# ScalarE writes minus the scaled values into z's PSUM columns, in place of a product with minus the identity

## The chip, the cores and the metric

One Trainium2 chip, one program on its 8 cores, no traffic between them: each core takes one sequence of the batch (2048 rows of 512 channels) and all of the weights. The metric is the device time in microseconds of the slowest core. Engines: PE is TensorE, DVE is VectorE, ACT is ScalarE, POOL is GpSimd, SP issues the DMAs.

## What is computed

The reference is one block: a layer norm, an attention with the delta rule, a layer norm and residual, then a linear layer on values rounded to 6 bits, again with a norm and residual. What matters here is the scan over time, for each of 16 heads of 32 channels:

```
q = l2norm(silu(conv(x @ Wq))) / sqrt(32);  k = l2norm(silu(conv(x @ Wk)));  v = silu(conv(x @ Wv))
err_t = (v_t - k_t S) * beta_t
S     = S + outer(k_t, err_t)
o_t   = q_t S
```

The kernel takes it in chunks of 32 steps. With S the state ahead of a chunk, z = k S - v (scaled by the norm of k), u = inverse * z is the chunk's errors, S grows by k^T u, and o = q S + p u.

## The kernel before, in words

**Tiles.** The 2048 rows of a core are 8 groups of 256 (`G`), each of 8 chunks of 32 steps (`NC`). A tile of the scan is 128 x 128: 4 rows of heads on the partitions, 4 on the columns (`q`).

**Bodies.** The program is a software pipeline. Body i does the front of group i (projections k, q, v, the gate g, beta, the convolution, the Gram products, the inverse of the triangular matrices), the scan of group i-1, the tail of group i-2 (norm of o, product with Wo, `y`) and the end of group i-3 (rounding, product with Wf, `f`). Each body has 24 slots, `3 * c + n`: for each chunk c of the scan its three steps. On TensorE they are `read_state` (n=0), `solve` (1) and `update` (2), L548 to L582; on ScalarE `move_z`, `move_u` and `move_state`, L741 to L752, each of which copies the PSUM result of the step to SBUF. The rest of a body's work hangs on the slots by tables written out by hand: `plan` on TensorE, `front_part`, `tail_part`, `last_part` on ScalarE and VectorE. Each engine works its list in order; semaphores alone tie the engines together.

**The scan's loop.** `read_state(g, c)` writes z into `z_ps`: one product of minus the identity with the chunk's scaled values `kv_tok` (L555), which opens the accumulation, and on top of it 16 products of 32 x 32 of the keys with the state (L545, helper `tiles`). Then 16 products q S go to `o_ps`. ScalarE copies z to `rhs` (L743), TensorE multiplies with the inverse into `u_ps` (`solve`), ScalarE copies that to `u_sb` (L747), TensorE adds k^T u to `state_ps`, which is never cleared (`update`), and ScalarE copies it to `state` (L751) for the next chunk. In the profile one fp32 product shows as two instructions. The product with minus the identity waits for `kscale_made` (GpSimd has made `kv_tok`) and `rhs_made` (the copy of the last z); the 16 products behind it wait for `state_made`.

**Around it.** In body i the first solve waits for `inv_t` of the group, the last thing that VectorE makes in body i-1. At slot 3 TensorE has nothing of `plan` between `read_state(1)` and `solve(1)`; slots 4 and 5 hold the projections q1 and v0, slots 6 to 9 `gram0` to `gram3`. `gram0` waits for `silu_made` of the second silu of q (the ACTIVATE that writes `kq`, L723, in slot 5 on ScalarE). ScalarE's slots 7 and 8 hold `divide_rows` (L824, 2 x 16 small activations), for whose result VectorE waits in slot 9. PSUM has 8 banks: 5 for `plan` (`bank0` to `bank4`), one `chain_ps` (z_ps and u_ps), one `state_ps`, one `o_ps`.

## Time and profile before

| what | value |
|---|---|
| median of 3 runs | 698.22 us (697.7 to 700.06) |
| profiled execution, its own time | 697.54 us |
| span of its slowest core (core 7) | 695.7 us; the others 689.4 to 694.6 |
| PE busy | 566.9 us, 81% of the span |
| DVE busy | 532.9 us, 77% |
| ACT busy | 334.4 us, 48% |
| POOL busy | 286.1 us, 41% |
| DMA | 30 GB/s on average |
| mean granted clock of TensorE, core 7 | 0.914 |

The profiled execution is 1.84 us longer than its span, and 0.68 us under the median of the runs. Busy shares are averages over stages with different limits: no engine's share says what ends a stage. The views below do: the chain of waits, followed back from the last instruction, and the timelines of TensorE and ScalarE, in which the number in square brackets is the idle time just ahead of an instruction and what ended it. A small copy by ScalarE of 128 x 128 takes 0.28 us; two that need not wait for each other start 0.17 us apart.

### The profile page before, as it was taken

The page shows a single profiled execution, that of the slowest core. Times are in us where ns is not written, and L with a number is a line of the kernel's source. Part 1 is how long each engine was busy: PE and PEld are TensorE (multiplying, and loading weights), DVE is VectorE, ACT ScalarE, POOL GpSimd, SP SyncE. Part 2 cuts the span into 40 slices and gives each one's busy share as a digit, 9 for nine tenths or more (in the row PEclk, how much of TensorE's full clock was granted, in tenths as well). Part 3 has the DMA queues.
Part 4 walks back from the last instruction along what each step waited for, and adds up shares of the span by engine and source line. Part 5 has one row for each costly group of instructions (what it writes and reads, how often), then busy time and mean ns, then how long its engine had stood idle before and what let it go on. Part 6 is the DMA issues. An engine that isn't in the chain of part 4 may idle for free.

```text
span 695.7 us, 32935 instructions; the slowest of 8 cores (689.4 to 695.7 us)
## 1 busy us (share of the span) xinstructions
PE 566.9 (81%) x14475; PEld 392.6 (56%) x14475; DVE 532.9 (77%) x1244; ACT 334.4 (48%) x987; POOL 286.1 (41%) x376
## 2 busy tenths in 40 slices
PE   1268357968699788998999899988998999689757
PEld 0145235756475666557756775576656755565323
DVE  0686996689897996899789988997899789842641
ACT  1257333752276538743774376447643763322221
POOL 4004603060956244643564356344634461531420
PEclk9979758988899789999999999999999999759887
DMA  6600000011000200002100110011002000110000
GB/s 180 217 1 2 7 25 2 4 34 64 2 4 5 63 3 4 4 4 63 35 4 3 47 51 4 3 55 44 3 4 64 5 4 3 63 35 3 31 31 31
DMA packets 10324, 21.05 MB, mean 30 GB/s; under 512 B 963, under 2 KB 963, under 8 KB 10182
## 3 DMA queue, kind: packets, MB, share of 16 engines
q1 hardware_dynamic: 10182, 18.95, 8.5%
q8 instruction: 115, 1.88, 1.1%
q14 instruction: 27, 0.22, 0.1%
HBM read 14.75 MB, written 4.19 MB: 27 GB/s over the span
## 4 chain that ended last, share of the span: by engine, by line
DVE 47%; PE 25%; issue 13%; ACT 11%; POOL 3%; DMA 1%; SPq 0%; POOLq 0%; ACTq 0%; DVEq 0%
DVE outer L1112 13%; DVE inv L1116 12%; ACT z_q L824 6%; PE bank L498 6%; DVE acc L1025 6%; PE bank L499 4%; PE bank L500 4%; PE chain_ps L545 3%; PE bank L533 3%; DVE inv L1096 2%; DVE inv_t L1122 2%; PE o_ps L545 2%; DVE v_tok L1089 1%; DVE k_tok L1082 1%; DVE w_part L977 1%
## 5 line engine op out<-in xcount | busy, mean ns | idle before, releaser
L1025 DVE SCALAR_TENSOR_TENSOR acc<-raw,params,acc 128x256 f32<-128x256 f32 x288 | 123.0, 485 | 15.0 <-ACT acc L712 14.5
L1112 DVE TENSOR_TENSOR outer<-inv 128x30 f32<-128x30 f32 (+14 forms) x240 | 88.6, 369 | 6.8
L1116 DVE TENSOR_TENSOR inv<-inv,outer 128x30 f32<-128x30 f32 (+14 forms) x240 | 87.2, 363 | 8.0
L591 PE MATMUL bank<-w_o,o_gated 128*128 128x512 f32 x128 | 65.7, 640 | 4.1 <-issue 4.1
L747 ACT ACTIVATE u_sb<-chain_ps 128x128 f32<-128x128 f32 x64 | 18.1, 283 | 102.3 <-PE chain_ps L545 102.2
L611 PE MATMUL bank<-w_f,late_rows 128*128 128x512 f32 x128 | 64.6, 633 | 0.0
L1441 POOL TENSOR_TENSOR o_rstd<-o_var,minus_half 128x16 f32<-128x16 f32 x16 | 48.4, 3033 | 27.2 <-DVE o_var L1138 27.2
L533 PE MATMUL bank<-kq 32*32 32x64 f32 x2048 | 55.2, 220 | 3.8 <-issue 3.5
L1413 POOL TENSOR_TENSOR kv_tok<-v_tok,k_norm 128x1024 f32<-128x1024 f32 x8 | 15.3, 1911 | 96.1 <-issue 96.1
L545 PE MATMUL chain_ps<-rhs,inv_t 32*32 32x32 f32 x2048 | 31.7, 199 | 26.5 <-DVE inv_t L1127 23.4
L751 ACT ACTIVATE state<-state_ps 128x128 f32<-128x128 f32 x64 | 17.6, 276 | 68.9 <-PE state_ps L545 68.7
L545 PEld LDWEIGHTS chain_ps<-rhs,inv_t 32*32 32x32 f32 x2048 | 24.6, 112 | 45.6 <-issue 45.4
L743 ACT ACTIVATE rhs<-chain_ps 128x128 f32<-128x128 f32 x64 | 17.9, 280 | 67.2 <-PE chain_ps L545 67.0
L533 PEld LDWEIGHTS bank<-kq 32*32 32x32 f32 x2048 | 35.1, 104 | 26.2 <-issue 25.5
L712 ACT ACTIVATE acc<-bank,params 128x256 f32<-128x256 f32 x96 | 49.7, 582 | 0.0
L824 ACT ACTIVATE z_q<-z_q,inv_scale 128x32 f32<-128x32 f32 x224 | 49.3, 327 | 0.0
L498 PE MATMUL bank<-x_hi,w_k_hi 128*128 128x256 f16 x128 | 39.7, 310 | 9.9 <-DVE x_lo L1032 8.1
L1427 POOL TENSOR_TENSOR neg_b_gram<-neg_b_gram,mask_rows 128x256 f32<-128x256 f32 x32 | 23.7, 757 | 52.6 <-DVE neg_b_gram L1073 52.6
L1409 POOL TENSOR_TENSOR k_norm<-ssk_eps,plus_half 128x32 f32<-128x32 f32 x8 | 43.7, 5459 | 0.0
L545 PEld LDWEIGHTS state_ps<-u_sb,k_tok 32*32 32x32 f32 x2048 | 24.0, 111 | 32.8 <-issue 32.8
L500 PE MATMUL bank<-x_hi,w_k_lo 128*128 128x256 f16 x128 | 39.6, 309 | 0.0
L545 PE MATMUL state_ps<-u_sb,k_tok 32*32 32x32 f32 x2048 | 30.9, 198 | 10.7 <-ACT u_sb L747 10.5
(179 smaller groups left out, 1548.3 us busy)
## 6 DMA issues: line engine op xcount, KB each, us to landing
x_in<-in_x_dram SPq DMA_DIRECT2D x8, 512.0 KB, 4.3
late_rows<-in_x_dram SPq DMA_DIRECT2D x7, 512.0 KB, 5.4
out_dram<-late_rows SPq DMA_DIRECT2D x12, 256.0 KB, 2.1
late_rows<-in_L_attn_Wk_dram SPq DMA_DIRECT2D x4, 256.0 KB, 6.5
late_rows<-in_L_attn_Wq_dram SPq DMA_DIRECT2D x4, 256.0 KB, 8.9
late_rows<-in_L_attn_Wv_dram SPq DMA_DIRECT2D x4, 256.0 KB, 9.4
late_rows<-in_L_attn_Wg_dram SPq DMA_DIRECT2D x4, 256.0 KB, 10.3
z_q<-in_L_ffn_weight_dram SPq DMA_DIRECT2D x2, 512.0 KB, 7.5
```

The costliest lines, as they stand in the source:

```text
L498: pe.matmul(dst, w_hi[name][:, kc, cols], x_hi[parity(g)][:, kc], start=(kc == 0), stop=False)
L500: last = pe.matmul(dst, w_lo[name][:, kc, cols], x_hi[parity(g)][:, kc], start=False, stop=(kc == Q4 - 1))
L533: last = pe.matmul(b[r, c], kq[parity(g)][r, 0, q, C * c:C * c + C], kq[parity(g)][r, :, q, C * c:C * c + C], start=True, stop=True)
L545: last = pe.matmul(dst[r, C * q:C * q + C], lhs(r, q), rhs_of(r, q), start=start, stop=stop, skip_group_check=first is not None)
L591: last = pe.matmul(b[:], o_gated[:, kc, P * n:P * n + P], w_o[:, kc], start=(kc == 0), stop=(kc == Q4 - 1))
L611: last = pe.matmul(b[:], x_dt[:, kc, P * n:P * n + P], w_f[:, kc], start=False, stop=(kc == Q4 - 1))
L712: act.activation(acc[item % 2][:, m], b[:, m], ACT.Identity, scale=conv_w[:, t, ch, TAPS - 1:TAPS], bias=conv_b[:, t, ch:ch + 1]).then_inc ...
L824: last = act.activation(part, part, ACT.Copy, scale=inv_scale[:, n, b:b + 1])
L1025: dve.scalar_tensor_tensor(a[:, m], r[:, m, j:j + G], conv_w[:, t, 2 * half + m, j:j + 1], a[:, m], ALU.mult, ALU.add).then_inc(conv_made. ...
L1112: dve.tensor_tensor(o, inv[:, j + 1:, j:j + 1].broadcast_to([P, n, j]), inv[:, j:j + 1, 0:j].broadcast_to([P, n, j]), ALU.mult).then_inc(s ...
L1116: dve.tensor_tensor(inv[:, j + 1:, 0:j], inv[:, j + 1:, 0:j], o, ALU.add).then_inc(s.sem, 1)
L1441: pool.tensor_tensor(o_rstd[:, cs].rearrange("p c q -> p (c q)"), o_var[:, cs].rearrange("p c q -> p (c q)"), minus_half[:, 0:Q4 * NC // N ...
```

## The change

z_ps moves from the bank of u_ps into the bank of `state_ps`, columns 128 to 255. The product with minus the identity stays for the very first chunk alone, where it opens the bank. For each of the other 63 chunks ScalarE writes minus the scaled values straight into z_ps (`begin_z`), and TensorE's 16 products of `read_state` add to what they find there; they wait for the new semaphore `z_begun`, as well as for `state_made`. In ScalarE's order `begin_z(g, c + 1)` stands right behind the copy of z of chunk c, and waits for that copy's own `rhs_made`; for the first chunk of a group it stands right ahead of `move_z(g, 0)` and waits for `kscale_made` too.

```diff
--- before.py
+++ after.py
@@ -182,8 +182,9 @@
         bank = [ctx.enter_context(nc.psum_tensor(f"bank{b}", [P, D], F32)) for b in range(BANKS)]
 
         chain_ps = ctx.enter_context(nc.psum_tensor("chain_ps", [P, D], F32))
-        z_ps, u_ps = chain_ps[:, 0:P], chain_ps[:, P:2 * P]
+        u_ps = chain_ps[:, 0:P]
         state_ps = ctx.enter_context(nc.psum_tensor("state_ps", [P, D], F32))
+        z_ps = state_ps[:, P:2 * P]
         o_ps = ctx.enter_context(nc.psum_tensor("o_ps", [P, D], F32))
 
 
@@ -200,6 +201,7 @@
         proj_full = signal("proj_full", 6)
         gram_full = signal("gram_full", 4)
         gate_full = signal("gate_full", 2)
+        z_begun = signal("z_begun", NC)
         z_full = signal("z_full", NC)
         u_full = signal("u_full", NC)
         s_full = signal("s_full", NC)
@@ -549,10 +551,12 @@
             def read_state(g, c):
 
                 p = parity(g)
-                if c == 0:
+                if (g, c) == (0, 0):
                     pe.wait_ge(kscale_made.sem, kscale_made.after(g, 2))
-                pe.wait_ge(rhs_made.sem, rhs_made.after(g, c))
-                pe.matmul(z_ps, minus_ident[:], kv_tok[p][:, :, c], start=True, stop=False, skip_group_check=True)
+                    pe.matmul(z_ps, minus_ident[:], kv_tok[p][:, :, c], start=True, stop=False, skip_group_check=True)\
+                      .then_inc(z_begun.sem, 1)
+                else:
+                    pe.wait_ge(z_begun.sem, z_begun.after(g, c + 1))
                 pe.wait_ge(state_made.sem, state_made.after(g, c))
                 pe.sem_inc(held, 1)
                 key, st = kq[p], state[c % 2]
@@ -577,7 +581,7 @@
                 pe.wait_ge(u_made.sem, u_made.after(g, c + 1))
                 pe.sem_inc(held, 1)
                 p = parity(g)
-                tiles(state_ps, lambda r, q: k_tok[p][r, q, c], lambda r, q: u_sb[r, q], first=(g == 0 and c == 0))\
+                tiles(state_ps, lambda r, q: k_tok[p][r, q, c], lambda r, q: u_sb[r, q], first=False)\
                     .then_inc(s_full.sem, 1)
                 tiles(o_ps, lambda r, q: p_t[p][r, q, c], lambda r, q: u_sb[r, q], first=False).then_inc(o_full.sem, 1)
 
@@ -738,9 +742,21 @@
                                bank[bank_no[f"g{half}"]][:].rearrange("p (m t) -> p m t", m=2), ACT.Silu,
                                scale=power[:, 4:5]).then_inc(gate_made.sem, 1)
 
+            def begin_z(g, c):
+
+                act.activation(z_ps.rearrange("p (q v) -> p q v", q=Q4), kv_tok[parity(g)][:, :, c], ACT.Copy, scale=-1.0)\
+                   .then_inc(z_begun.sem, 1)
+
             def move_z(g, c):
+                if c == 0 and g > 0:
+                    act.wait_ge(kscale_made.sem, kscale_made.after(g, 2))
+                    act.wait_ge(rhs_made.sem, rhs_made.after(g, 0))
+                    begin_z(g, 0)
                 act.wait_ge(z_full.sem, z_full.after(g, c + 1))
                 act.activation(rhs[:].rearrange("p q v -> p (q v)"), z_ps, ACT.Copy).then_inc(rhs_made.sem, 1)
+                if c + 1 < NC:
+                    act.wait_ge(rhs_made.sem, rhs_made.after(g, c + 1))
+                    begin_z(g, c + 1)
 
             def move_u(g, c):
                 act.wait_ge(u_full.sem, u_full.after(g, c + 1))
```

How it moves instructions, at two places. First ScalarE in body 4, slots 3 to 5, chunk 1 of the scan. Before:

```order
L743 ACTIVATE rhs<-chain_ps 128x128
L705 ACTIVATE raw<-hist 128x2x3
L706 ACTIVATE raw<-bank 128x2x256
L708 ACTIVATE hist<-bank 128x6
L712 ACTIVATE acc<-bank,params 128x256 x2
L684 ACTIVATE beta_tanh<-bank,half_power_b 128x256
L747 ACTIVATE u_sb<-chain_ps 128x128
L723 ACTIVATE kq<-acc 128x512
L806 ACTIVATE z_q<-late_rows,shift_ln,rstd_ln 128x512
L751 ACTIVATE state<-state_ps 128x128
```

Now (line numbers are 4 to 16 higher):

```order
L756 ACTIVATE rhs<-state_ps 128x128
L747 ACTIVATE state_ps<-kv_tok 128x128
L709 ACTIVATE raw<-hist 128x2x3
L710 ACTIVATE raw<-bank 128x2x256
L712 ACTIVATE hist<-bank 128x6
L716 ACTIVATE acc<-bank,params 128x256 x2
L688 ACTIVATE beta_tanh<-bank,half_power_b 128x256
L763 ACTIVATE u_sb<-chain_ps 128x128
L727 ACTIVATE kq<-acc 128x512
L822 ACTIVATE z_q<-late_rows,shift_ln,rstd_ln 128x512
L767 ACTIVATE state<-state_ps 128x128
```

The new row is `state_ps<-kv_tok`, between the copy of z and the first tap of the convolution's third item; beta's tanh, the copy of u and the silu stand one row later. The order of the rest is the same.

Second TensorE in the same body, from the last product of beta's projection to the first of q's. Before:

```order
L500 MATMUL bank<-x_hi,w_b_lo 128x256
L555 MATMUL chain_ps<-kv_tok,minus_ident 128x128
L545 MATMUL chain_ps<-state,kq 32x32 x16
L545 MATMUL o_ps<-state,kq 32x32 x16
L545 MATMUL chain_ps<-rhs,inv_t 32x32 x16
L498 MATMUL bank<-x_hi,w_q_hi 128x256
L499 MATMUL bank<-x_lo,w_q_hi 128x256
```

Now (line numbers are 2 higher):

```order
L502 MATMUL bank<-x_hi,w_b_lo 128x256
L547 MATMUL state_ps<-state,kq 32x32 x16
L547 MATMUL o_ps<-state,kq 32x32 x16
L547 MATMUL chain_ps<-rhs,inv_t 32x32 x16
L500 MATMUL bank<-x_hi,w_q_hi 128x256
L501 MATMUL bank<-x_lo,w_q_hi 128x256
```

The row `chain_ps<-kv_tok,minus_ident` (two instructions in the profile) is gone, and z goes to `state_ps`; nothing else has moved.

## Rows read from the trace of the kernel before

**Rows 1.** The chain of waits, 340 to 396 us (start, length, what was waited through).

```profile
340.90 0.22 PE chain_ps L555 x2
...
341.80 0.21 issue
342.01 0.54 PE bank L533 x16
...
345.99 0.20 ACT raw L705
...
355.68 1.76 DVE acc L1025 x5
...
393.58 1.94 DVE inv_t L1122
```

**Rows 2.** Timeline of TensorE, 334 to 339 us (start, length, line, instruction, [idle before it]).

```profile
334.24 0.27 PE L500 MATMUL bank<-x_hi,w_b_lo 128*128 128x256 f16 x1
334.35 0.39 PE L555 MATMUL chain_ps<-kv_tok,minus_ident 128*128 128x128 f32 x2
334.67 0.45 PE L545 MATMUL chain_ps<-state,kq 32*32 32x32 f32 x32
...
338.53 0.27 PE L500 MATMUL bank<-x_hi,w_q_lo 128*128 128x256 f16 x1
338.73 0.45 PE L545 MATMUL state_ps<-u_sb,k_tok 32*32 32x32 f32 x32
```

**Rows 3.** Timeline of ScalarE, 335 to 346 us.

```profile
335.20 0.28 ACT L743 ACTIVATE rhs<-chain_ps 128x128 f32<-128x128 f32 x1 [0.92 <-PE chain_ps L545]
335.37 0.20 ACT L705 ACTIVATE raw<-hist 128x6 f32<-128x6 f32 x1
...
339.26 0.28 ACT L751 ACTIVATE state<-state_ps 128x128 f32<-128x128 f32 x1 [0.46 <-PE state_ps L545]
...
341.26 0.66 ACT L723 ACTIVATE kq<-acc 128x512 f32<-128x512 f32 x1
...
345.82 0.28 ACT L747 ACTIVATE u_sb<-chain_ps 128x128 f32<-128x128 f32 x1 [2.09 <-PE chain_ps L545]
```

**Rows 4.** TensorE's waits over the whole span (total, times, longest).

```profile
PE chain_ps L545 <- DVE inv_t L1127: 23.4, 8, 5.1
```

**Rows 5.** Timeline of TensorE, the first solve of bodies 4 and 5.

```profile
326.26 0.45 PE L545 MATMUL chain_ps<-rhs,inv_t 32*32 32x32 f32 x32 [2.28 <-DVE inv_t L1127]
...
396.11 0.45 PE L545 MATMUL chain_ps<-rhs,inv_t 32*32 32x32 f32 x32 [1.41 <-DVE inv_t L1127]
```

**Rows 6.** Busy time by stretch at body starts; the third number from the end is PEclk.

```profile
183.00:191.00 8.00, 6.76 (x121) 4.90 (x122) 5.17 (x7) 2.64 (x8) 7.45 (x8) 0.57 0.01 2
255.00:259.00 4.00, 4.00 (x51) 2.94 (x40) 2.93 (x9) 2.36 (x7) 3.40 (x10) 0.57 0.00 0
327.00:331.00 4.00, 4.00 (x23) 2.82 (x20) 3.59 (x10) 2.14 (x7) 3.32 (x9) 0.58 0.85 251
396.00:400.00 4.00, 3.83 (x117) 3.27 (x118) 3.59 (x9) 2.61 (x8) 3.41 (x9) 1.00 0.46 124
465.00:469.00 4.00, 4.00 (x124) 3.43 (x116) 3.59 (x10) 2.81 (x9) 3.40 (x10) 1.00 0.46 110
535.00:539.00 4.00, 4.00 (x23) 2.95 (x22) 3.11 (x9) 2.36 (x7) 3.40 (x9) 0.57 0.72 203
```

**Rows 7.** Timeline of ScalarE, move_u of chunk 2 in body 5.

```profile
414.56 0.28 ACT L747 ACTIVATE u_sb<-chain_ps 128x128 f32<-128x128 f32 x1 [2.22 <-PE chain_ps L545]
```

**Rows 8.** Timeline of TensorE in body 8, 603 to 613 us.

```profile
608.32 0.38 PE L545 MATMUL o_ps<-state,kq 32*32 32x32 f32 x12 [2.29 <-issue]
...
611.38 0.43 PE L545 MATMUL chain_ps<-state,kq 32*32 32x32 f32 x15
612.47 0.47 PE L545 MATMUL chain_ps<-state,kq 32*32 32x32 f32 x17 [0.66 <-issue]
```

**Rows 9.** Timeline of ScalarE in body 8, 610 us.

```profile
610.36 0.28 ACT L751 ACTIVATE state<-state_ps 128x128 f32<-128x128 f32 x1 [0.85 <-PE state_ps L545]
```

## The prediction

> **What bounds the kernel now.** I read the chain of waits first, since no engine is busy all the time. It splits a steady body of 69.85 us (396.11 less 326.26, [rows 5]) into three stages. From the first solve [rows 5] TensorE is on the chain, through projections, the scan's steps and the first Gram products. Then, from 345.99 to 355.68 us, ScalarE is (convolution taps, a silu, the 32 small activations of `divide_rows`), and from 355.68 us to the end of `inv_t`, 40 us, VectorE alone [rows 1]. The next body's first solve waits for that `inv_t`. The product that the change removes stands on this chain twice in a body, for chunks 1 and 2, with 0.22 us a time (the second is the first row of [rows 1]); the other six lie in VectorE's stage or ahead of the first solve. In body 8, the last group's scan, it is on the chain four more times. All of this recurs in bodies 1 to 7, at the same places.
>
> Next I read the timelines of TensorE and ScalarE around these places [rows 2, 3], for what a product really costs and who is late next, and then TensorE's waits and its clock at the body starts [rows 4 to 6].
>
> **What a removed product gives at full clock.** Beta's last product starts at 334.24, the product with minus the identity at 334.35, the first of z's own at 334.67: 0.43 us from start to start. The same step without it, from a projection's last product at 338.53 to the state's first at 338.73, is 0.20 [rows 2]. So a removed product gives 0.23 us where TensorE is the one waited for, and 63 x 0.23 = 14.5 us over the kernel. Most of it has cover.
>
> - Chunk 1, in TensorE's stage: everything behind it starts 0.23 us earlier, `update(1)` and ScalarE's copy of the state too, for which ScalarE stands idle 0.46 us [rows 3]. This is kept.
> - Chunk 2: behind it stands `gram0`, which waits for the silu that writes `kq`. That starts at 341.26 and ends at 341.92, and the first Gram product starts at 342.01 after a gap of 0.21 [rows 1, 3]. TensorE is early there already; it would wait 0.44 us in place of 0.21. Nothing is kept beyond chunk 1's gain.
> - Chunks 3 to 7 run beside VectorE's stage: nothing on the path. TensorE reaches the body's end 5 x 0.23 = 1.15 us earlier and waits longer for `inv_t`.
>
> Six of the seven bodies so give 0.23 us, 1.4 us in all. In body 3 ScalarE also centres Wf behind this place and is late itself, so I count nothing for it.
>
> **What the new copy costs.** I price `begin_z` at 0.28 us as the other copies of 128 x 128 [rows 3]; none here writes PSUM or reads scattered blocks of SBUF, so my bounds are 0.17 (the distance of two copies that overlap) and 0.66 (the silu of 128 x 512 from SBUF, [rows 3]). It waits for the end of the copy of z, 0.28, and not for the usual 0.17. What stands behind it therefore starts about 0.30 us later.
>
> - Its own reader is `read_state` of the next chunk, us later; only `state_made` counts there. Cover: solve, `move_u`, update.
> - Behind it at chunk 1: a convolution item, beta's tanh, `move_u(1)`, a silu, a norm, then `move_state(1)`, ahead of which ScalarE is idle 0.46 us [rows 3]. Of this 0.30 is used and 0.16 left. If that cover goes, the rest counts fully in each body.
> - At chunk 2 it falls into ScalarE's idle time of 2.09 us ahead of `move_u(2)` [rows 3], and the ten-us stage of ScalarE holds no `begin_z`: chunk 3's copy comes at its end, after `divide_rows`. Nothing.
> - At chunk 0 z now waits for ScalarE's `move_state`, `move_o` and `begin_z`, some 0.3 us more; the first solve has 1.41 us of slack or more for `inv_t` [rows 5]. Nothing.
>
> **The last group's scan.** Its chunks 1 to 4 run at half clock. There ScalarE has copied the state by 610.36 + 0.28 = 610.64, TensorE could go on 0.09 later, as `gram0` did behind its silu, at 610.73, and z's own products start at 611.38 [rows 8, 9]. So 0.65 us a chunk, 2.6 in four. But TensorE stalls there with nothing to wait for but its own instructions: 2.29 us up to 608.32, 0.66 up to 612.47 [rows 8], in the middle of a run of equal products. If the end of such a stall is set by when instructions arrive, an earlier TensorE only stalls longer. Between 0 and 2.6 I take 0.65: the two chunks with a long stall behind them give nothing, the other two half. The Trainium skill (Runtime: NRT & Kernel Launch, section Instruction fetch mechanics) says that an engine's instructions are streamed in blocks and that crossing a block is mostly hidden. The stalls in these rows speak against that for this scan; by the page all 2.6 us would be kept.
> Chunks 5 to 7 run at full clock between products with Wo and Wf, TensorE without a gap: 3 x 0.23 = 0.7 us. The tail follows from there.
>
> **What the clock takes.** After the wait for `inv_t` TensorE is at its lower level, 1.2 GHz, for some 3.4 us in bodies 3, 4 and 7 (mean 0.57 over 4 us) and is not in bodies 5 and 6 (1.00) [rows 6]. The eight waits are 23.4 us in sum, the longest 5.1 [rows 4]; body 4's was 2.28 and had the low stretch, body 5's 1.41 and had none [rows 5]. From the first solve to `move_u(2)` it is 345.82 - 326.26 = 19.56 us in body 4 and 414.56 - 396.11 = 18.45 in body 5 [rows 3, 5, 7]: a low stretch costs 1.1 us on the path. The change makes each wait 1.15 - 0.3 = 0.85 us longer. Two of the five bodies 3 to 7 have no low stretch yet. I take one more, 1.1 us; the bounds are 0 and 2.2.
>
> **Sum:** -1.4 - 0.65 - 0.7 + 1.1 = -1.65 us on the profiled execution's 697.54, 695.9. That execution is 0.68 under the median of the runs, so against the 698.22 shown this is 696.6.
>
> **Rivals.**
>
> A. *The gains are kept.* The stalls are not of fixed end and the low stretches stay as they are: -1.4 - 2.6 - 0.7 = -4.7, 693.5. For it: the stall lengths differ (2.29, 0.66), so something other than a steady arrival may set them, and two of the five body starts have no low stretch now. Against: the stalls stand in runs without a semaphore.
>
> B. *The second product counts too.* If `gram0`'s wait is not for the silu, chunk 2 gives another 6 x 0.23 = 1.4: 695.2. Against it stands the silu's end, 0.09 us ahead of the Gram product.
>
> C. *The clock takes more than the product gave: slower.* Where the wait was longest, at body 2's start, the mean is 0.57 over 8 us, two low stretches' worth [rows 4, 6]. If the longer waits bring two in each of bodies 3 to 7, that is 10 in place of 3, 7 x 1.1 = 7.7 us, against 2.75 gained: +4.95, 703.2. It decides for slower from five more on. For it: waits of 2.3 would become 3.1, half way to 5.1. The Trainium skill (TensorE: Matmul & The Clock Gate, section HAM oscillation) says that a wait that is long enough puts the clock back each time anew, which is this rival. Against: only the longest wait shows two.
>
> D. *`begin_z` is too long for its cover.* From 0.46 us of delay on, ScalarE sets `move_state(1)`. At 0.60 each body loses 0.14 of its 0.23; 6 x 0.14 = 0.8 us, 697.4. This is also what is left if the change does not free TensorE's stage as it says.
>
> **How the numbers follow.** Some 0.3%, 2.1 us, is what a measurement of this kernel tells from no change: the line to faster is 696.1, to slower 700.3. The forecast has 0.45, A 0.24, B 0.13, C 0.13, D 0.05. The forecast and D are within the line, 0.50; A and B faster, 0.37; C slower, 0.13. The likeliest value is 696.6. The range reaches down to A with its neighbours, 693.2, and up past the forecast with both low stretches and no gain in chunks 1 to 4 of the last scan (+1.75, 698.3) to the start of C, 700.6.
>
> **What would show it.** In the changed profile: 63 fewer pairs on TensorE, and 63 copies into `state_ps` on ScalarE with 63 x 0.28 = 18 us more busy there. Step by step: 0.20 us from beta's last product to z's first; a gap of about 0.4 ahead of the first Gram product; ScalarE's idle time ahead of `move_state(1)` about 0.16; the eight waits for `inv_t` longer by nearly 1 us each; one or two more low stretches; stalls in the last scan longer than before. It is wrong if that last scan (first solve to last update) is shorter by over 2 us, if low stretches come twice in a body, or if ScalarE has no idle time left ahead of `move_state(1)`.

## The result, and the profile after

The changed kernel takes 703.93 us (median, 702.52 to 715.96) beside 700.26 us for the kernel before on the same chip: a ratio of 1.0061, 95% interval 1.0041 to 1.0082. It is slower by 0.6%, about 4 us. The forecast was 1.65 us faster, 696.6 us, with a range of 693.2 to 700.6. Of the 7.3 us between 696.6 and 703.93, 2.0 are no effect of the change: the kernel before itself stands at 700.26 here and not at 698.22. Put on 698.22, the ratio makes 702.5 us, which is above the range too.

For differences of one or two us the time of the slowest of eight cores is a coarse measure, so the text below also gives the **mean span** of a kernel: the mean over all its executions and cores, without those pairs of neighbouring cores (0 and 1, 2 and 3, ...) whose mean granted clock was under 0.893, since such pairs occur in executions of every kernel and disturb it. Its standard error is 0.2 to 0.45 us. The kernel before has 694.0 us (mean of 533 pairs), the changed kernel 695.9 and, on a second chip, 697.1; both together 696.6. The difference is 2.6 us, with a standard error of 0.3; it stays between 2.2 and 2.6 us if the limit of 0.893 is put anywhere from 0.87 to 0.905.

TensorE, core 7, body 4 of the changed kernel: the start of z of chunk 1, and `solve(1)` behind it (start, length, line, instruction, [idle before it]).

```profile
331.05 0.27 PE L502 MATMUL bank<-x_hi,w_b_lo 128*128 128x256 f16 x1
331.25 0.45 PE L547 MATMUL state_ps<-state,kq 32*32 32x32 f32 x32
...
332.20 0.25 PE L547 MATMUL chain_ps<-rhs,inv_t 32*32 32x32 f32 x4 [0.20 <-ACT rhs L756]
333.55 0.44 PE L547 MATMUL chain_ps<-rhs,inv_t 32*32 32x32 f32 x28 [1.09 <-issue]
```

The first two rows answer to [rows 2]: from beta's last product to z's first it is 0.20 us now, where 0.43 stood. That is the forecast's first step, and it holds. The last two are new. In the middle of the 32 equal products of a solve TensorE stands still for 1.09 us, and no semaphore is in play: the page calls it "issue". The forecast looked for such stalls in the last scan only.

ScalarE at the same place, and at the copy of the state in bodies 4 and 5, to be read beside [rows 3].

```profile
331.78 0.28 ACT L756 ACTIVATE rhs<-state_ps 128x128 f32<-128x128 f32 x1 [0.69 <-PE state_ps L547]
332.09 0.28 ACT L747 ACTIVATE state_ps<-kv_tok 128x128 f32<-128x128 f32 x1
332.31 0.19 ACT L709 ACTIVATE raw<-hist 128x6 f32<-128x6 f32 x1
...
338.84 0.28 ACT L767 ACTIVATE state<-state_ps 128x128 f32<-128x128 f32 x1 [3.12 <-PE state_ps L547]
```

```profile
408.24 0.28 ACT L767 ACTIVATE state<-state_ps 128x128 f32<-128x128 f32 x1 [0.15 <-PE state_ps L547]
```

`begin_z` takes 0.28 us, as priced. What stands behind it starts 0.53 us after the copy of z in place of 0.17: 0.36 later, where 0.30 was forecast. In body 5 ScalarE is idle 0.15 us ahead of the state's copy, as forecast (0.16). In body 4 it is idle 3.12 us there, since TensorE comes late, after the stall and at half clock.

TensorE ahead of body 5's first Gram product (in the kernel before it was 0.21 us in body 4 [rows 1]):

```profile
410.99 0.43 PE L535 MATMUL bank<-kq 32*32 32x64 f32 x16 [0.43 <-issue]
```

TensorE's waits over the whole span on core 7, to be read beside [rows 4].

```profile
PE chain_ps L547 <- DVE inv_t L1143: 27.1, 8, 6.4
...
PE o_ps L547 <- issue: 7.5, 8, 2.9
...
PE state_ps L547 <- ACT state_ps L747: 4.9, 7, 0.9
PE state_ps L547 <- issue: 4.4, 9, 1.4
```

The waits for `inv_t` grew from 23.4 to 27.1 us, 0.46 each and not the 0.85 forecast. The row with L747 says why: TensorE now waits 0.7 us at each group's first z for ScalarE's `begin_z` (L747), and this takes part of what the five products gave.

First solves of bodies 4 and 5 [rows 5], and the granted clock by stretch (third number from the end) where [rows 6] showed it.

```profile
324.24 0.45 PE L547 MATMUL chain_ps<-rhs,inv_t 32*32 32x32 f32 x32 [1.71 <-DVE inv_t L1143]
```

```profile
395.52 0.65 PE L547 MATMUL chain_ps<-rhs,inv_t 32*32 32x32 f32 x32 [2.55 <-DVE inv_t L1143]
```

```profile
324.00:328.00 4.00, 3.56 (x87) 2.97 (x88) 3.59 (x10) 2.36 (x7) 3.48 (x9) 1.00 0.29 80
334.00:338.00 4.00, 4.00 (x22) 2.95 (x23) 3.60 (x9) 1.72 (x4) 4.00 (x3) 0.57 0.01 4
396.00:400.00 4.00, 4.00 (x36) 3.01 (x27) 3.40 (x10) 2.36 (x7) 3.32 (x10) 0.63 0.75 215
465.00:469.00 4.00, 4.00 (x121) 3.39 (x122) 3.43 (x9) 2.62 (x8) 3.40 (x10) 1.00 0.62 205
534.00:538.00 4.00, 3.19 (x88) 2.73 (x86) 3.24 (x10) 3.17 (x11) 3.15 (x9) 1.00 0.64 203
```

Body 5 waited 1.41 us before and kept its full clock; it waits 2.55 now, and TensorE falls to 1.2 GHz (mean 0.63). Body 4 starts at full clock this time and falls ten us later, behind the stall of 1.09 us. Bodies 6 and 7 are at full clock. One core shows which places to look at, not how often: for that the eight cores of every trace below are counted.

The last group's scan on core 7, to be read beside [rows 8].

```profile
599.75 0.88 PE L547 MATMUL chain_ps<-rhs,inv_t 32*32 32x32 f32 x32 [4.00 <-DVE inv_t L1143]
...
601.53 0.66 PE L547 MATMUL o_ps<-u_sb,p_t 32*32 32x32 f32 x32
602.19 0.65 PE L547 MATMUL state_ps<-state,kq 32*32 32x32 f32 x32
602.73 0.33 PE L547 MATMUL o_ps<-state,kq 32*32 32x32 f32 x8
605.99 0.49 PE L547 MATMUL o_ps<-state,kq 32*32 32x32 f32 x21 [2.94 <-issue]
...
610.23 0.57 PE L547 MATMUL state_ps<-state,kq 32*32 32x32 f32 x25 [1.38 <-issue]
...
613.99 0.58 PE L547 MATMUL o_ps<-u_sb,p_t 32*32 32x32 f32 x26 [0.90 <-issue]
...
617.55 0.59 PE L547 MATMUL state_ps<-u_sb,k_tok 32*32 32x32 f32 x27 [0.63 <-issue]
...
620.96 1.54 PE L603 MATMUL bank<-ident,late_rows 128*128 128x128 f32 x6 [0.60 <-issue]
```

The kernel before at the same steps, the rows that [rows 8] does not have:

```profile
603.77 0.66 PE L545 MATMUL o_ps<-u_sb,p_t 32*32 32x32 f32 x32
604.35 0.80 PE L555 MATMUL chain_ps<-kv_tok,minus_ident 128*128 128x128 f32 x2
605.08 0.65 PE L545 MATMUL chain_ps<-state,kq 32*32 32x32 f32 x32
...
616.13 0.53 PE L545 MATMUL o_ps<-u_sb,p_t 32*32 32x32 f32 x19 [0.80 <-issue]
...
620.12 0.48 PE L545 MATMUL state_ps<-u_sb,k_tok 32*32 32x32 f32 x20 [0.20 <-issue]
```

z starts 0.66 us after the update's last products began (602.19 less 601.53); before, with the product in between, it was 1.31 us (605.08 less 603.77). So the 0.65 us a chunk are really given. And they are taken again: the stalls on this core are 2.94, 1.38, 0.90, 0.63 and 0.60 us, 6.45 in sum, where they were 2.29, 0.66, 0.80 and 0.20 us, 3.95 in sum. On this core four chunks gave 2.6, the stalls took 2.5.

### The profile page after: what moved, and what is told of

Read it like the earlier page. It is cut to its first block, busy times and chain, and to the rows that moved or that the text cites. A ratio compares the mean times of both kernels' runs of the same rounds, so it can differ in the third digit from the quotient of the medians.

```text
span 703.5 us, 32746 instructions; the slowest of 8 cores (693.2 to 703.5 us)
## 1 busy us (share of the span) xinstructions
PE 563.5 (80%) x14349; PEld 377.2 (54%) x14349; DVE 534.1 (76%) x1244; ACT 350.8 (50%) x1050; POOL 286.3 (41%) x376
## 4 chain that ended last, share of the span: by engine, by line
DVE 47%; PE 23%; issue 14%; ACT 13%; POOL 3%; DMA 1%; SPq 0%; POOLq 0%; ACTq 0%; DVEq 0%
DVE outer L1128 12%; DVE inv L1132 12%; ACT z_q L840 7%; DVE acc L1041 6%; PE bank L500 5%; PE bank L501 4%; PE bank L502 4%; DVE inv L1112 2%; PE state_ps L547 2%; PE bank L535 2%; DVE inv_t L1138 2%; PE chain_ps L547 2%; ACT acc L716 2%; DVE v_tok L1105 1%; DVE k_tok L1098 1%
## 5 line engine op out<-in xcount | busy, mean ns | idle before, releaser
L615 PE MATMUL bank<-w_f,late_rows 128*128 128x512 f32 x128 | 66.4, 649 | 0.0
L535 PE MATMUL bank<-kq 32*32 32x64 f32 x2048 | 57.6, 226 | 3.5 <-issue 2.8
L767 ACT ACTIVATE state<-state_ps 128x128 f32<-128x128 f32 x64 | 17.6, 274 | 71.3 <-PE state_ps L547 70.9
L756 ACT ACTIVATE rhs<-state_ps 128x128 f32<-128x128 f32 x64 | 17.9, 280 | 62.0 <-PE state_ps L547 61.8
L1443 POOL TENSOR_TENSOR neg_b_gram<-neg_b_gram,mask_rows 128x256 f32<-128x256 f32 x32 | 23.6, 751 | 56.8 <-DVE neg_b_gram L1089 56.7
L500 PE MATMUL bank<-x_hi,w_g_hi 128*128 128x256 f16 x128 | 38.3, 299 | 2.5 <-issue 1.4
```

Of the source, the lines that this page charges most:

```text
L500: pe.matmul(dst, w_hi[name][:, kc, cols], x_hi[parity(g)][:, kc], start=(kc == 0), stop=False)
L535: last = pe.matmul(b[r, c], kq[parity(g)][r, 0, q, C * c:C * c + C], kq[parity(g)][r, :, q, C * c:C * c + C], start=True, stop=True)
L615: last = pe.matmul(b[:], x_dt[:, kc, P * n:P * n + P], w_f[:, kc], start=False, stop=(kc == Q4 - 1))
```

## The experiments

Two theories stood at the start. T: the loss sits in the last scan. S: it sits in the steady bodies, by shifted stalls or by ScalarE's copies. All runs were timed against the kernel before on their chip.

**The change in a part of the groups.** In e1 the last group's scan has the product back, in e2 all groups but the last.

```diff
+        def by_pe(g, c):
+            return (g, c) != (0, 0) and (g == groups - 1)
+        # e2: (g, c) != (0, 0) and (g < groups - 1)
...
+                elif by_pe(g, c):
+                    pe.wait_ge(rhs_made.sem, rhs_made.after(g, c))
+                    pe.matmul(z_old, minus_ident[:], kv_tok[p][:, :, c], start=True, stop=False, skip_group_check=True)\
+                      .then_inc(z_begun.sem, 1)
```

> ScalarE starts z in groups 0 to 6; in the last group's scan TensorE's product with minus the identity is back for all 8 chunks, into its old columns. Theory T (the loss of 3.7 us sits in the last scan and its tail, where TensorE's clock stays low longer and instruction stalls take what the product gave): the time is that of the kernel before, 0 to +1 us against it, ratio 0.999 to 1.002, and the last scan's low stretch is 11 to 13 us long again. Rival S (the loss sits in the steady bodies, by shifted instruction stalls or by ScalarE's later copies): slower than the kernel before by 3 us or more, ratio 1.004 to 1.007, and the last scan is as before.

> The product is kept in groups 0 to 6 (but for its old place, all as before); ScalarE starts z in the last group's scan alone. Theory T: slower than the kernel before by 2 to 4 us, ratio 1.003 to 1.006, with a low stretch of about 15 us in the last scan in place of 12 and a wait of z on begin_z at chunk 0 only. Rival S: within 1 us of the kernel before.

e1 came out at 1.009 (1.0045 to 1.0136), mean span 698.8; e2 at 0.9968 (0.9928 to 1.0009), 694.2. T fell: without the change in the last scan the kernel is slower still. But the simple S does not stand either, since e1's last scan, with the same instructions on TensorE as before, took 49.7 us from the first solve to the eighth (mean of the undisturbed cores), against 45.8 before and 47.0 in the changed kernel. It had stalls of 2.4, 1.3, 0.8, 1.2 and 0.8 us at other places than before. A scan whose code is unchanged was 3.8 us longer after 55 products ahead of it had been taken out.

**TensorE's part and ScalarE's part.** e3 is the changed kernel with the product kept as well, e4 the kernel before without it and without ScalarE's copies (z lacks the term of v in chunks 1 to 7).

```diff
 # e3, in read_state
                 else:
+                    if c == 0:
+                        pe.wait_ge(kscale_made.sem, kscale_made.after(g, 2))
+                    pe.matmul(chain_ps[:, P:2 * P], minus_ident[:], kv_tok[p][:, :, c], start=True, stop=True)
                     pe.wait_ge(z_begun.sem, z_begun.after(g, c + 1))
 # e4, in read_state
-                pe.matmul(z_ps, minus_ident[:], kv_tok[p][:, :, c], start=True, stop=False, skip_group_check=True)
+                if c == 0:
+                    pe.matmul(z_ps, minus_ident[:], kv_tok[p][:, :, c], start=True, stop=False, skip_group_check=True)
```

> The changed kernel with the product kept too, into 128 unused columns of its old bank, so that TensorE issues what it issued before and ScalarE has its 63 copies as well. If what hurts is that TensorE has less to do or that its instructions lie otherwise against the places where they arrive (theory T and half of rival S): as the kernel before, 0 to +1.5 us, since ScalarE's copies have cover. If ScalarE's copies and the wait of z on them hurt (the other half of S): slower than the kernel before by 4 us or more, up to 14 us as the products cost their 0.23 us again, and slower than the changed kernel.

> The kernel before without the product of chunks 1 to 7 and with nothing in its place, so z lacks the term of v in these chunks (left out of the computation). TensorE's part of the change alone. If TensorE's emptier or shifted program hurts by itself: slower than the kernel before by 2 to 4 us. If ScalarE's copies hurt: faster than the kernel before, by the 1.4 + 0.7 + 0.65 us of the prediction, 2 to 3 us, and the changed kernel's last scan, with its longer low stretch, is not seen here.

e3: 1.004 (0.9983 to 1.0097), mean span 695.1. e4: 1.0028 (0.9992 to 1.0063), mean span 696.8, 2.3 us above the 694.5 of the kernel before on that chip. With TensorE's work as it was, ScalarE's 63 copies cost 0.6 us (standard error 0.4; 3.3 us if the limit of 0.893 is put at 0.87, but the profiled stretches of the table further down, 250.6 us against 250.2, show no loss of that size). So ScalarE's copies are not the main loss. With work taken from TensorE and none added anywhere, the kernel is slower by mean span, though the ratio's interval holds 1. In its trace all of that stands in the last scan: from its first to its eighth solve e4 takes 50.1 us against 45.8, with 10.2 us of stalls ahead of the fifth, while its steady stretches sum to 250.2 us as those of the kernel before. e4 was run at one place of the program only, and the next experiments show that the place alone moves a kernel by about 3 us, so e4 does not show what the removed products cost by themselves.

**The same kernel at another place of the program.** The place of an operation is the number of products that stand ahead of it in TensorE's program. The stalls of a trace stand at the same instruction on nearly all cores, and the next stands 126 or 127 products later (in the changed kernel the last scan's are ahead of the 13160th, 13287th, 13413th, 13539th and 13666th product of TensorE's program). Counted with the weight loads and semaphore instructions between them, neighbours in the last scan are 255 to 257 instructions apart. If so, products that cost nothing, put in at the very start, must move them onto other operations.

```diff
             pe.wait_ge(init_pool, init_pool_steps)
+            for k in range(32):
+                r = slice(C * (k % 4), C * (k % 4) + C)
+                pe.matmul(o_ps[r, P:P + C], ident[r, 0:C], ident[r, 0:C], start=True, stop=True)
```

An fp32 product is two in the profile, so 32 of them move the program by 64, half of 126; 64 move it by 128, one whole distance; 96 by one and a half.

> The changed kernel once more, as it is, beside the next three on one chip. Slower than the kernel before by 2 to 4 us; TensorE stalls without a semaphore at the same instructions as in its first trace, 1.3 us in z of the last scan's chunk 2 and 0.8 us in the transposes behind it, on nearly all cores.

> The changed kernel with 32 more 32x32 products of the identity into unused columns, where TensorE waits for its first rows (3 to 13 us), so nothing waits for them: only the place of every later instruction in TensorE's program moves by 32 pairs. Theory F (what the loss is made of are stalls at fixed places in the program, about every 130 pairs, and the removed products slid the scan's steps against these places): the stalls stay at the same counts in the program and so fall on other operations, and the time moves by 1 to 4 us, in either direction. Rival S (the clock, or ScalarE's later copies): the time is the changed kernel's within 0.7 us.

> The same with 64 pairs. Theory F: the sum of the stalls of the last scan and the tail behind it goes with the time, between these four kernels; one of them should be as good as the kernel before or better by the prediction's 1.65 us. Rival S: no difference.

> The same with 96 pairs. Theory F: as for 64, another sum and another time. Rival S: no difference.

> The kernel before with the 32 early pairs of products that gave the changed kernel 4 us back (they take 64 places in TensorE's program). Theory F: the kernel before stood well by luck, with one stall of 1.3 us in its last scan, and moved by half a block it stands worse: slower than the kernel before by 1 to 3 us, with stalls of 2 to 5 us in the last scan and behind it. Rival: the stalls trouble the changed kernel alone; within 0.7 us of the kernel before.

> The kernel before with 16 early pairs. Theory F: another sum of stalls in the last scan, the time between that of the kernel before and 4 us more, and it goes with that sum. Rival: within 0.7 us of the kernel before.

> The kernel before with 48 early pairs, as for 16. The mean over the four places (0, 16, 32, 48) is the kernel before without the luck of its place: I expect it 1 to 2 us above the kernel before.

> The changed kernel with 16 early pairs. With the places 0 and 32 measured (697.1 and 694.0 us mean span), theory F expects a time between 693 and 699. If the change itself gives the 1.65 us forecast once the places are averaged out, the mean of the changed kernel over the four places is 1 to 2 us below that of the kernel before over the same four.

> The changed kernel with 48 early pairs: the fourth place. With mean spans of 697.1, 695.4 and 694.0 us at the places 0, 16 and 32, theory F expects 694 to 697; the mean over the four places is then about 695.5, against 694.6 for the kernel before, so the change itself costs nearly 1 us where 1.65 gained were forecast.

e9 to e11 are the kernel before with 32, 16 and 48 such products, e12 and e13 the changed kernel with 16 and 48. Theory F, that the stalls stand at fixed places of the program and the edit slid the operations against them, held for the changed kernel. Its stalls in the last scan on core 7 with 32 and with 96 early products:

```profile
604.47 0.54 PE L550 MATMUL state_ps<-u_sb,k_tok 32*32 32x32 f32 x24 [0.85 <-issue]
...
608.71 0.58 PE L550 MATMUL chain_ps<-rhs,inv_t 32*32 32x32 f32 x26 [1.84 <-issue]
...
613.46 0.58 PE L550 MATMUL o_ps<-state,kq 32*32 32x32 f32 x26 [1.84 <-issue]
...
617.48 0.58 PE L550 MATMUL state_ps<-state,kq 32*32 32x32 f32 x27 [1.14 <-issue]
```

```profile
608.03 0.54 PE L550 MATMUL state_ps<-u_sb,k_tok 32*32 32x32 f32 x24 [0.58 <-issue]
612.27 0.58 PE L550 MATMUL chain_ps<-rhs,inv_t 32*32 32x32 f32 x26 [1.84 <-issue]
617.04 0.58 PE L550 MATMUL o_ps<-state,kq 32*32 32x32 f32 x26 [1.86 <-issue]
621.06 0.58 PE L550 MATMUL state_ps<-state,kq 32*32 32x32 f32 x27 [1.14 <-issue]
```

Moved by one whole distance, every stall cuts the same group of 32 into the same 24, 26, 26 and 27. The mean spans agree with that: 0 and 64 give 697.1 and 696.4 us, 32 and 96 give 694.0 and 694.0. The whole set is in this table (mean span in us, ratio of the times with its interval).

| early products | before | changed |
|---|---|---|
| 0 | 694.0 | 696.6; 1.0061 (1.0041 to 1.0082), again 1.0052 (1.0019 to 1.0084) |
| 16 | 695.3; 1.0002 (0.9971 to 1.0033) | 695.4; 1.0009 (0.9978 to 1.0039) |
| 32 | 693.8; 1.0011 (0.9985 to 1.0037) | 694.0; 0.9982 (0.9954 to 1.001) |
| 48 | 695.0; 1.0011 (0.9979 to 1.0042) | 694.4; 1.0024 (0.9999 to 1.005) |
| mean of the four | 694.5 | 695.1 |
| 64 | | 696.4; 1.0035 (1.0005 to 1.0065) |
| 96 | | 694.0; 1.0009 (0.998 to 1.0038) |

Of the 2.6 us between the kernels as they are, 2.0 belong to the place; 0.6 (standard error 0.2 from the executions; only four places were tried, over which the kernel before varies by 1.5 us and the changed one by 2.6) are left when the place is averaged out. By the ratios only the changed kernel with 0 and with 64 early products is told from the kernel before. Three expectations missed here. The mean of the changed kernel over the four places was expected 1 to 2 us under that of the kernel before, and is above it. With 32 early products the kernel before lost nothing by mean span, where 1 to 3 us were expected, and it averages only 0.5 us above its own place 0, not 1 to 2: it stood well, but most of the luck is the changed kernel's bad one, whose place 0 is 1.5 us above its average.

**The clock.** Left is that the changed kernel averages 0.6 us more, not 1.65 less. In all traces I counted, on the cores that stood undisturbed, TensorE's wait ahead of each first solve of bodies 3 to 7 and whether it fell to 1.2 GHz in the 18 us behind. Kernel before and its like (before, e2, e9 to e11): mean wait 1.97 us, a fall in 72 of 190 starts, 38%. Changed kernel and its like (after, e1, e5 to e8, e12, e13): 2.43 us, 179 of 300, 60%. At the place without early products alone the shares lie closer: 37 of 70 starts for before and e2, 61 of 100 for after, e1 and e5. e3, which has both the product and ScalarE's copies, waited 1.86 us and fell in 8 of 30 starts; e4, which has neither, waited 2.37 us and fell in 19 of 40: the falls go with the wait and not with the copies. Over all traces up to e13, e3 and e4 among them, a wait under 2 us was followed by a fall 35 times of 156, a longer one 243 times of 404. To test that the wait does it (theory K), e14 puts five products (1.15 us) back where the removed ones left TensorE idle, and e15 and e16 place products inside the wait.

```diff
 # e14, in solve
                 if c == 0:
+                    for _ in range(5):
+                        pe.matmul(chain_ps[:, 3 * P:4 * P], minus_ident[:], ident[:], start=True, stop=True)
                     pe.wait_ge(invt_made.sem, invt_made.after(g, 2))
 # e15 and e16, in solve
                 if c == 0:
+                    fill(2)
+                    if g in (0, 1, groups - 1):
+                        pe.wait_ge(inv_step.sem, inv_step.after(g, 2 * (C - 2) - 8))
+                        fill(6)
+                    pe.wait_ge(inv_step.sem, inv_step.after(g, 2 * (C - 2)))
+                    fill(6)
                     pe.wait_ge(invt_made.sem, invt_made.after(g, 2))
```

> The changed kernel with 5 products of 128x128 into unused columns ahead of each wait for inv_t, 1.15 us of work at the place where the five removed products of chunks 3 to 7 left TensorE idle. It also moves the last scan by about half a block, so it is to be held against the changed kernel at the places 32 and 48. Theory K (in the steady bodies the longer wait for inv_t brings the low clock on more often: with waits of 2.4 us in place of 2.0 it came in 60% of the body starts in place of 38%): waits shorter by 1.1 us, low clock in under 35% of the starts of bodies 3 to 7, the seven stages from inv_t to the next inversion shorter by 2 to 3 us in sum than in the changed kernel. Rival (the clock is lost by ScalarE's later copies or by stalls inside the stage): as many low stretches as in the changed kernel, no gain in the stages.

> The changed kernel with products into unused columns placed inside the wait for inv_t: two on arrival, six more (1.4 us) once the inversion's last step is done, 2.35 us ahead of inv_t; in the long waits of groups 0, 1 and 7 six more some 2 us earlier. No gap is then over 2 us in bodies 3 to 7. Theory K: low clock in under 20% of the starts of bodies 3 to 7 and less in bodies 1 and 2, the seven stages shorter by 3 to 6 us in sum, the kernel faster than the kernel before by 2 us or more. Rival: low stretches come as before, or six products at the lower clock, 2.8 us, come too late for inv_t and cost up to 0.5 us a body.

> The same with 32 early pairs, for the place. Theory K and F together: faster than the kernel before by 2 us or more, and 0 to 3 us from the run without the pairs, in either direction, by the stalls of the last scan.

e14: 1.0023 (0.9981 to 1.0066), mean span 693.5; waits of 1.22 us, a fall in 25% of the starts. Its steady stretches are 2.6 to 3.1 us shorter in sum than those of the changed kernel with 48 and 32 early products, as expected, but its mean span is only 0.9 and 0.5 us under theirs, which is not clear of noise: its last scan has 7.1 us of stalls against 5.6 and 5.0. e15: 0.9939 (0.9914 to 0.9963), mean span 688.8, a fall in 5%. e16: 0.9929 (0.9903 to 0.9956), 693.5 us, mean span 687.6, no fall in any start of bodies 3 to 7. In e16, core 7, the filled wait of body 5, and the clock at the starts of bodies 5 to 7:

```profile
385.21 2.16 PE L577 MATMUL chain_ps<-ident,minus_ident 128*128 128x128 f32 x16
388.31 0.45 PE L550 MATMUL chain_ps<-rhs,inv_t 32*32 32x32 f32 x32 [0.94 <-DVE inv_t L1156]
```

```profile
389.00:393.00 4.00, 4.00 (x96) 3.43 (x95) 3.59 (x10) 3.16 (x11) 3.32 (x9) 1.00 0.66 209
456.00:460.00 4.00, 4.00 (x67) 3.59 (x66) 2.51 (x6) 2.27 (x7) 3.40 (x10) 1.00 0.54 168
526.00:530.00 4.00, 4.00 (x96) 3.43 (x95) 3.24 (x10) 3.16 (x11) 3.23 (x9) 1.00 0.67 202
```

The useful work is untouched; eight products of nothing stand in each wait (fourteen in three of them), and the kernel takes 693.5 us where the kernel before takes 700.5 on the same chip. The mean spans of the changed kernel over its places (694.0 to 697.1 us) are far from 688.8 and 687.6, so the gain is not one of place, though these products move the later ones too. With the falls gone when the wait is filled, theory K is shown. e16 has the lowest median and mean span of all runs; its ratio does not differ from that of e17 below.

**The change without the clock.** The same products in the kernel before, into unused columns of `state_ps`, which one more product at the start of the program opens.

```diff
+                            pe.matmul(state_ps[:, P:2 * P], minus_ident[:], ident[:], start=False, stop=True, skip_group_check=True)
```

> The kernel before with the same products in the wait for inv_t (two, then six, six more in three long waits; they accumulate into unused columns of state_ps). The low clock at the body starts is then out of both kernels, and the change can be told without it. Theory K: the seven stages from inv_t to the next inversion come to 244 to 246 us, some 1 us above those of the changed kernel with these products (243.7 and 244.1), as the forecast had it for the product of chunk 1 (0.23 a body); the kernel before so gains 5 to 6 us as well. Rival (the products repair something that only the changed kernel has): the kernel before gains under 3 us, and its stages stay above 247.

> The same with 32 early pairs, for the second place. Over both places the kernel before with these products should be 1 to 2 us above the changed kernel with them (688.8 and 687.6 us mean span), which is the forecast's -1.65 without its clock term; if the two are equal, stalls or ScalarE's copies take the rest also where the clock is full.

e17: 0.992 (0.9893 to 0.9948), mean span 689.6. e18: 0.9931 (0.9899 to 0.9962), 689.5. With the products the kernel before averages 689.5 over the two places, the changed kernel 688.2: the change gives 1.3 us (standard error 0.35) once the clock is out of it. The two pairs ran on two chips, on which the kernel before itself had 693.2 and 693.8; each taken off its own chip's, the change gives 1.9 us (standard error 0.5). The kernel before gained 3.7 us on its chip by the products, where 5 to 6 were expected. The times of the slowest core do not tell the two apart.

**What each term measured.** The stretch from `inv_t` to the begin of VectorE's next inversion is the one that varies; VectorE's own part, 271 to 272 us in sum over the groups, is the same in every trace. Its sum over the seven bodies, and in the 19 us behind each `inv_t` the stalls (TensorE's idle time put down to "issue", without that just ahead of a body's first Gram product, which is the wait for the silu) and the clock lost (length of a low stretch times one less the granted clock), in us, in the profiled executions, means of undisturbed cores:

| kernel | seven stretches | stalls | clock lost |
|---|---|---|---|
| before; e2 | 250.2; 250.7 | 1.8; 2.3 | 8.1; 8.0 |
| before with 16, 32, 48 | 250.6, 249.8, 248.7 | 2.1, 2.9, 3.4 | 7.3, 6.5, 5.3 |
| changed; e5; e1 | 251.4; 254.9; 254.0 | 4.3; 5.2; 4.7 | 8.9; 11.0; 11.0 |
| changed with 16, 32, 48 | 250.7, 252.2, 251.7 | 2.3, 2.5, 3.4 | 9.7, 10.5, 9.8 |
| changed with 64, 96 | 252.2, 249.8 | 4.3, 2.2 | 9.3, 8.3 |
| e3; e4 | 250.6; 250.2 | 2.4; 2.9 | 5.8; 8.8 |
| e14 (changed, five products ahead of the wait) | 249.1 | 3.3 | 6.2 |
| e15, e16 (changed, filled) | 244.1, 243.7 | 2.7, 2.2 | 0.3, 1.1 |
| e17, e18 (before, filled) | 244.6, 245.0 | 2.4, 1.7 | 0.0, 0.9 |

A straight-line fit over every body and core of these traces says what each is worth in time: 0.97 us for a us of stall (standard error 0.02), 0.84 for a us of clock lost (0.01), and for the change itself 0.20 us less a body (0.02); 0.26 less with the product gone and no copy (e4), 0.22 more with both (e3). What is left unexplained is 0.32 us for a single stretch.

The last scan, from its first solve to its fifth (chunks 0 to 3), and the stretch to the sixth:

| kernel | first to fifth solve | of it stalls | without | fifth to sixth |
|---|---|---|---|---|
| before; with 16, 32, 48 | 23.0; 23.6, 23.5, 23.0 | 4.6; 4.5, 4.7, 3.9 | 18.5; 19.1, 18.8, 19.1 | 8.6; 10.2, 9.9, 10.1 |
| changed; with 16, 32, 48 | 23.5; 23.6, 22.6, 22.7 | 7.2; 7.2, 5.0, 5.6 | 16.2; 16.3, 17.6, 17.2 | 9.9; 10.1, 9.7, 10.3 |
| changed with 64, 96 | 23.7, 22.5 | 7.5, 5.0 | 16.2, 17.6 | 10.0, 10.1 |
| e4 | 26.4 | 10.2 | 16.2 | 10.0 |

## Why the prediction was wrong

- **A removed product gives 0.23 us a body where TensorE is waited for.** Right. 0.20 us from beta to z where 0.20 was forecast, and 0.20 a body in the fit: 1.4 us over seven bodies, where 1.4 over six was forecast.
- **Chunk 2 gives nothing.** Right. In body 5 TensorE waits 0.43 us ahead of the first Gram product, where 0.44 was forecast.
- **`begin_z` has cover.** Right in the steady bodies: 0.28 us long, a delay of 0.36 for 0.30, ScalarE's idle time ahead of the state's copy 0.15 for 0.16. The wait of a group's first z for it, 0.7 us, was larger than the 0.3 forecast, and harmless, as it stands ahead of a longer wait.
- **The last scan keeps 0.65 of 2.6 us.** The mechanism was right: without the stalls the four chunks are 2.3 us shorter (18.5 to 16.2), and the stalls grew by 2.6 (4.6 to 7.2). The size was wrong: 0.4 us were lost in place of 0.65 kept. At the places 16, 32 and 48 the four chunks were 0.0, 0.9 and 0.3 us shorter. e4 shows how wide that goes, 10.2 us of stalls with the same products removed.
- **Chunks 5 to 7 give 0.7.** The two stretches at full clock are 14.12 and 13.68 us, 0.44 for two products, as priced. The third lies in the stretch from the fifth to the sixth solve, which grew by 1.2 us: TensorE came back to 2.4 GHz 28.0 us behind the first solve, where it was 24.2. The kernel before came back early there at its own place, and at none of its other three (9.9 to 10.2 us). No term of the sum stood for that.
- **The clock takes 1.1.** Right in sign, too small. Over all places the count was right, one more low stretch: 60% of five starts is 3.0, 38% is 1.9. At the kernel's own place it is 3.0 against 2.6. The clock lost over seven bodies is 9.8 us in the mean of the changed kernels and 7.0 in that of the kernels before, 2.8 x 0.84 = 2.4 us; at its own place 10.3 against 8.1, 1.8 us. Bodies 1 and 2 lost more as well, on which I had put nothing, and of the 2.2 us more at its own place 0.9 are in body 4, where the stall shown above stands.
- **The step that failed most was one that is not in the sum.** I left the stalls in the steady bodies as they were. In the changed kernel at its own place they take 4.7 us in the 19 us behind `inv_t` (mean of after, e1 and e5), in before and e2 2.0: 2.7 us more on the path, the largest single term. One of them is the 1.09 us in `solve(1)` of body 4 shown above; in e5 it stands on six cores with 2.4 us in the mean. Body 4's stretch alone is 2.1 us longer than before (37.8 and 35.7 us). At the places 16, 32 and 48 the stalls of the steady bodies are the same in both kernels, 2.8 us in the mean: this term is one of place.

So at its own place: product -1.4, stalls +2.6 (2.7 by 0.97), clock +1.8 (10.3 less 8.1, by 0.84) in the steady bodies, and +1.2 in the last scan from first to eighth solve (45.8 to 47.0). The terms of the steady bodies make 3.0; the stretches themselves differ by 3.0 (253.4 less 250.5). With the last scan it is over 4 us for these profiled executions, which lie apart by more than the kernels do in the mean, 2.6 us.

Of the three signs that were to show the forecast wrong, two did not come: the last scan was not over 2 us shorter, and ScalarE's idle time ahead of the state's copy was left. The third, low stretches twice in a body, is absent from the trace of the result and came now and then in the others: the 18 us behind a first solve of bodies 3 to 7 held two low stretches' worth in 23 of 300 starts of the changed kernels (8 of 40 in e5, the same program run again) and in 3 of 190 of the kernels before. The largest failed step lay outside of all three.

Rival C had the right sign for a part of the reason: the clock took more than the forecast, though by two low stretches in 23 of 300 starts and not in each. That its 703.2 us lies next to the 703.93 measured is luck: it asked for 7.7 us of clock, and it counts from a kernel before that is 2.0 us faster. The Trainium skill (TensorE: Matmul & The Clock Gate, section HAM oscillation) describes waits that put the clock back each time anew. The traces agree in part: 60% of the starts fell for waits of 2.4 us, 5% and none with the wait filled (e15, e16).

On the stalls the forecast weighed another sentence of the Trainium skill (Runtime: NRT & Kernel Launch, section Instruction fetch mechanics), that instructions come in blocks of 256 and that crossing a block is mostly hidden. The distance agrees, 255 to 257 instructions. "Mostly hidden" does not agree: the crossings stand on the path with 0.2 to 4.6 us each on single cores in these scans. By that sentence of the Trainium skill all 2.6 us of the last scan's first four chunks would have been kept; at the kernel's own place none were. That the stalls are this fetching fits their places, their distance and what the early products did; no run shows the fetch itself, and what sets the length of a stall stays open.

## What to carry to other kernels

Before you price a removed instruction, look for idle time that waits for nothing ("issue") in a run of equal products, note how far apart such stalls stand, and expect every one behind the edit to land elsewhere: time the two versions at three or four places of the program, by harmless products at its start, before you call a difference of half a per cent a gain or a loss. Work taken from an engine ahead of a wait does not vanish but lengthens the wait; on TensorE that was paid for in clock by the work behind it (a fall in 60% of the starts for 38%), so count the starts at low clock over all cores and not on one. Where TensorE waits for another engine each round, a few products of nothing inside the wait, released by a semaphore that comes a little ahead of the awaited one, gave the kernel before 4.4 us of mean span (3.7 against its own chip) and the changed kernel 7.1, over the places 0 and 32; the change itself gives 1.3 to 1.9.

## What the hardware showed that was not expected

- TensorE's stalls without a semaphore stand at fixed counts of its program, the same on all or nearly all of eight cores, 126 or 127 products apart (255 to 257 instructions); moved by 128 products they cut the same groups at the same product. One of 3.6 us stands in the changed kernel's last scan (mean of eight cores).
- The clock fell not only after a wait for another engine: in body 4 it fell behind an instruction stall of 1.09 us (0.57 over 334 to 338 us).
- Taking 56 products from TensorE and giving no engine anything in return made the kernel 2.3 us slower by mean span (e4), at the one place of the program at which it was run; in its trace the loss stands in the last scan (50.1 us against 45.8).
